# Graph network layers: encoded edges stored once as float32, and split into high and low parts in the message steps

**Trace summary.** The page is one execution under the profiler, slowest core; times in us unless marked ns, Lnnn a source line. Parts: engine busy times, 40 slices in busy tenths (PEclk is TensorE's granted clock), DMA queues, the critical chain, the costliest instruction groups (busy, mean ns, idle before and its releaser), DMA issues. The chain is left out here.

```text
span 4153.1 us, 96679 instructions
## 1 busy us (share of the span) xinstructions
PE 3291.8 (79%) x24491; PEld 2885.3 (69%) x24491; DVE 2519.4 (61%) x7055; ACT 1634.3 (39%) x3645; POOL 1419.2 (34%) x1419
## 2 busy tenths in 40 slices
PE   0445869888885499999649999965999996199788
PEld 0123548666564299999629999962999995199666
DVE  5712452448876666666566666656666665698543
ACT  0001436114443155555315555531555553176000
POOL 0400000003222166666316766631676673000000
PEclk9655569989997799999879999987999998599889
DMA  0000239446663277777327777732777773221334
GB/s 25 0 1 36 110 111 293 162 144 221 225 221 134 73 215 215 212 215 213 105 82 214 213 214 214 213 95 88 214 213 214 213 214 89 62 88 59 128 128 158
DMA packets 376607, 627.93 MB, mean 151 GB/s; under 512 B 54768, under 2 KB 217051, under 8 KB 376407
## 3 DMA queue, kind: packets, MB, share of 16 engines
q1 hardware_dynamic: 308052, 419.28, 32.9%
q0 software_dynamic: 61280, 167.27, 13.0%
q10 hardware_dynamic: 7200, 40.50, 2.4%
HBM read 514.92 MB, written 111.93 MB: 151 GB/s over the span
## 5 line engine op out<-in xcount | busy, mean ns | idle before, releaser
L1398 POOL DMA_INDIRECT l_msg_got<-send_rows,l_msg_idx x1272 | 1216.4, 956 | 801.6 <-issue 527.2
L1493 PE MATMUL l_msg_ps<-l_w,l_msg_hid_t 128*128 128x128 f32 x4992 | 657.8, 274 | 0.0
L1533 ACT ACTIVATE l_msg_hid_t<-l_msg_ps 128x512 f32<-128x512 f32 x627 | 374.9, 598 | 646.6 <-PE l_msg_ps L1484 645.6
L1493 PEld LDWEIGHTS l_msg_ps<-l_w,l_msg_hid_t 128*128 128x128 f32 x4992 | 610.6, 191 | 0.0
L1478 PE MATMUL l_msg_ps<-l_msg_edge,l_we_h 128*128 128x256 f32 x2508 | 603.3, 303 | 0.0
L1426 DVE TENSOR_TENSOR l_msg_msg_b<-l_msg_ps,l_b 128x256 f32<-128x256 f32 x624 | 264.9, 425 | 327.3 <-PE l_msg_ps L1493 323.6
L1174 PE MATMUL l_spread_ps<-l_spread_parts,l_spread_at 125*125 125x384 bf16 x2500 | 432.7, 332 | 27.6 <-DMA l_spread_at<-a_cols 22.7
L1439 DVE TENSOR_TENSOR l_agg<-l_agg,l_msg_ps_a 125x256 f32 x627 | 263.9, 421 | 292.4 <-issue 291.8
L1478 PEld LDWEIGHTS l_msg_ps<-l_msg_edge,l_we_h 128*128 128x128 f32 x2508 | 433.1, 190 | 0.0
L1525 ACT CAST l_msg_near<-l_recv_hl 125x512 fp32r x630 | 390.6, 620 | 94.3 <-issue 36.8
L1472 PE MATMUL l_msg_ps<-ident,l_msg_got 128*128 128x128 f32 x2508 | 379.5, 273 | 48.8 <-DMA l_msg_got<-send_rows,l_msg_idx 48.8
(11 more groups left out here) (312 smaller groups left out, 5213.8 us busy)
## 6 DMA issues: line engine op xcount, KB each, us to landing
l_msg_edge<-edges SPq DMA_DIRECT2D x636, 256.0 KB
l_spread_at<-a_cols SPq DMA_DIRECT2D x75, 800.0 KB, 4.3
edges<-encode_both SPq DMA_DIRECT2D x114, 512.0 KB, 2.9
l_msg_rel_b<-rel_rows SPq DMA_DIRECT2D x636, 64.0 KB
encode_raw<-in_edge_attr SPq DMA_DIRECT2D x228, 128.0 KB, 2.2
l_msg_got<-send_rows,l_msg_idx POOLq DMA_INDIRECT x1272
a_cols<-l_spread_at ACTq DMA_DIRECT2D x25, 800.0 KB, 8.2
a_rows<-count_a_sb ACTq DMA_DIRECT2D x25, 782.0 KB, 3.3
```

Of the source, the lines that this page charges most:

```text
L1398: pool.indirect_dma_start(got[m][:, h, :], None, p_dram, bass.IndirectOffsetOnAxis(ap=idx[m][:, h:h + 1], axis=0)).then_inc(gathered[m], 16)
L1493: ins = nc.tensor.matmul(ps2[q][:, h, 0:D], hid_t[q][:, c, h * 128:(h + 1) * 128], M.w2[:, c, :], start=(c == 0), stop=(c == 1))
L1533: nc.scalar.activation(hid_t[q][:, :, :], ps1[q][:, :, :], ACT.Relu).then_inc(relu1, 1)
```

**Timings so far.**

| | before |
|---|---|
| time, median of 3 runs | 4152.72 us (4151.05 to 4153.01) |
| the profiled execution: time | 4154.84 us |
| the profiled execution: span | 4153.1 us |
| TensorE busy | 3291.8 us (79%) |
| VectorE busy | 2519.4 us (61%) |
| ScalarE busy | 1634.3 us (39%) |
| mean granted clock of TensorE | 0.88 |

**Task.**

```python
n = _layer_norm(jax.nn.gelu(nodes @ w_node + b_node), ln_n_scale, ln_n_offset)
e = _layer_norm(jax.nn.gelu(edges @ w_edge + b_edge), ln_e_scale, ln_e_offset)
for l in range(NUM_LAYERS):
    x = jnp.concatenate([n[senders], n[receivers], e], axis=-1)
    m = jax.nn.relu(x @ msg_w1[l] + msg_b1[l])
    m = jax.nn.relu(m @ msg_w2[l] + msg_b2[l])
    agg = jax.ops.segment_sum(m, receivers, num_segments=N)
...
```

**Change tried.** The encoder's result is copied from PSUM as plain float32 and stored once, half the bytes. The two bias products become one: the high part lies in row 0, the low part in row 32 and zeros between them, so one product over 33 rows adds both. In the message steps the edges are loaded as float32; ScalarE rounds them to the high part, right after its ReLU, and VectorE subtracts for the low part, behind the one-hot columns. TensorE's edge products wait for that subtraction and no longer for the load. The float32 tile has four buffers, the split one has two.

```diff
--- before.py
+++ after.py
@@ -789,23 +789,23 @@
...
-        wt, bias = p.sb("wt", [D, D]), p.sb("bias", [1, B, D])
-        bias_h, bias_l, ones = p.sb("bias_h", [1, B * D], F32R), p.sb("bias_l", [1, B * D], F32R), p.sb("ones", [1, 128], F32R)
+        wt, bias = p.sb("wt", [D, D]), p.sb("bias", [33, B, D])
+        bias_h, bias_hl, ones = p.sb("bias_h", [33, B * D], F32R), p.sb("bias_hl", [33, B * D], F32R), p.sb("ones", [33, 128], F32R)
...
-        both = [p.sb(f"both{m}", [128, B, 2, D], F32R) for m in four]
+        encoded = [p.sb(f"encoded{m}", [128, B, D]) for m in four]
...
             sp.dma_start(wt[:, :], w_edge).then_inc(consts, 16)
-            for b in range(B):
-                sp.dma_start(bias[:, b, :], b_edge.rearrange("(a n) -> a n", a=1)).then_inc(consts, 16)
+            sp.wait_ge(bias_split, 1)
+            for row in (0, 32):
+                for b in range(B):
+                    sp.dma_start(bias[row:row + 1, b, :], b_edge.rearrange("(a n) -> a n", a=1)).then_inc(consts, 16)
...
             def store(c, m, n):
-                at_least(sp, low_ready, c + 1)
-                sp.dma_start(edges[:, bass.ds((c * B).value, B), :, :].rearrange("p b c d -> p (b c d)"),
-                             both[m][:, :, :, :].rearrange("p b c d -> p (b c d)").bitcast(F32)).then_inc(stored[m], 16)
+                at_least(sp, ready, c + 1)
+                sp.dma_start(edges[:, bass.ds((c * B).value, B), :].rearrange("p b d -> p (b d)"),
+                             encoded[m][:, :, :].rearrange("p b d -> p (b d)")).then_inc(stored[m], 16)
...
-                for part in (bias_l, bias_h):
-                    nc.tensor.matmul(ps_lin[b][:, :, :].rearrange("p k d -> p (k d)"), ones[:, :], part[:, :],
-                                     start=part is bias_l, stop=False, skip_group_check=True)
+                nc.tensor.matmul(ps_lin[b][:, :, :].rearrange("p k d -> p (k d)"), ones[:, :], bias_hl[:, :],
+                                 start=True, stop=False, skip_group_check=True)
                 for k in range(B):
                     ins = nc.tensor.matmul(ps_lin[b][:, k, :], raw_t[b][:, k, :], wt[:, :], start=False, stop=k == B - 1,
                                            skip_group_check=True)
...
             def transpose_back(c, m, n):
                 b = m % 2
                 at_least(pe, norm_done, c + 1)
-                at_least(pe, low_ready, c - 1)
+                at_least(pe, ready, c - 1)
                 for k in range(B):
                     ins = nc.tensor.transpose(ps_out[b][:, k, :], normed[b][:, k, :], K.ident[:, :])
                 ins.then_inc(back, 1)
 
-            pe.wait_ge(consts, 16 * (B + 1))
-            pe.wait_ge(bias_split, 3)
+            pe.wait_ge(consts, 16 * (2 * B + 1))
+            pe.wait_ge(bias_split, 6)
             pipeline(pe, CHUNKS, [(1, transpose_in), (0, linear), (-2, transpose_back)])
...
-            def copy_high(c, m, n):
+            def copy_back(c, m, n):
                 b = m % 2
                 at_least(act, back, c + 1)
                 at_least(act, stored[m], n * 16)
-                nc.scalar.copy(both[m][:, :, 0, :], ps_out[b][:, :, :]).then_inc(high_ready, 1)
-            pipeline(act, CHUNKS, [(1, copy_in), (0, gelu), (-3, copy_high)])
+                nc.scalar.copy(encoded[m][:, :, :], ps_out[b][:, :, :]).then_inc(ready, 1)
+            pipeline(act, CHUNKS, [(1, copy_in), (0, gelu), (-3, copy_back)])
...
-            def take_low(c, m, n):
-                b = m % 2
-                at_least(dve, high_ready, c + 1)
-                nc.vector.tensor_tensor(both[m][:, :, 1, :], ps_out[b][:, :, :], both[m][:, :, 0, :].bitcast(F32), ALU.subtract).then_inc(low_ready, 1)
+
             flat = bias[:, :, :].rearrange("p k d -> p (k d)")
-            dve.wait_ge(consts, 16 * (B + 1))
-            nc.vector.tensor_copy(ones[:, :], K.ones[0:1, 0:128]).then_inc(bias_split, 1)
+            nc.vector.memset(bias[:, :, :], 0.0).then_inc(bias_split, 1)
+            nc.vector.tensor_copy(ones[:, :], K.ones[0:33, 0:128]).then_inc(bias_split, 1)
+            dve.wait_ge(consts, 16 * (2 * B + 1))
             nc.vector.tensor_copy(bias_h[:, :], flat).then_inc(bias_split, 1)
-            dve.wait_ge(bias_split, 2)
-            nc.vector.tensor_tensor(bias_l[:, :], flat, bias_h[:, :].bitcast(F32), ALU.subtract).then_inc(bias_split, 1)
-            pipeline(dve, CHUNKS, [(0, take_stats), (-3, take_low), (0, take_moments), (-1, normalise(0)), (0, take_variance),
-                                   (-1, normalise(1))])
+            dve.wait_ge(bias_split, 3)
+            nc.vector.tensor_copy(bias_hl[:, :], flat).then_inc(bias_split, 1)
+            dve.wait_ge(bias_split, 4)
+            nc.vector.tensor_tensor(bias_hl[32:33, :], flat[32:33, :], bias_h[32:33, :].bitcast(F32), ALU.subtract).then_inc(bias_split, 2)
+            pipeline(dve, CHUNKS, [(0, take_stats), (0, take_moments), (-1, normalise(0)), (0, take_variance), (-1, normalise(1))])
...
-        edge = [p.sb(f"edge{m}", [D, 2, 2, 128], F32R) for m in four]
+        edge_f = [p.sb(f"edge_f{m}", [D, 256]) for m in four]
+        edge = [p.sb(f"edge{q}", [D, 2, 256], F32R) for q in two]
...
                 if waits:
-                    at_least(sp, first, g - 3)
-                sp.dma_start(edge[m][:, :, :, :].rearrange("p t c l -> p (t c l)").bitcast(F32),
-                             edges[:, bass.ds((g * 2).value, 2), :, :].rearrange("p t c l -> p (t c l)")).then_inc(e_in[m], 16)
+                    at_least(sp, edge_low, g - 3)
+                sp.dma_start(edge_f[m][:, :], edges[:, bass.ds((g * 2).value, 2), :].rearrange("p t l -> p (t l)")).then_inc(e_in[m], 16)
...
                     at_least(dve, first, g - 1)
                 nc.vector.tensor_scalar(oh_t[q][:, :], rel_b[m][:, :], K.lane_f[:, 0:1], None, ALU.is_equal).then_inc(oht_ready, 1)
 
+            def edge_rest(g, q, m):
+                at_least(dve, edge_high, g + 1)
+                nc.vector.tensor_tensor(edge[q][:, 1, :], edge_f[m][:, :], edge[q][:, 0, :].bitcast(F32), ALU.subtract).then_inc(edge_low, 1)
+
...
@@ -1442,6 +1446,7 @@
                 q = k % 2
                 bias(g, q)
                 columns(g + 2, q, *nth(turn, k, 2), True)
+                edge_rest(g + 2, q, (k + 2) % 4)
                 rows(g + 2, (k + 2) % 4)
                 low_part(g, q)
                 w = window(dve, g - 1)
...
-                at_least(pe, e_in[m], n * 16 + 16)
+                at_least(pe, edge_low, g + 1)
                 for c in two:
                     out, cols = ps1[q][:, c, :], slice(c * 128, (c + 1) * 128)
                     for part, weights in ((1, M.we_h), (0, M.we_l), (0, M.we_h)):
-                        nc.tensor.matmul(out, weights[:, cols], edge[m][:, :, part, :], start=False, stop=False, skip_group_check=True)
+                        nc.tensor.matmul(out, weights[:, cols], edge[q][:, part, :], start=False, stop=False, skip_group_check=True)
                 at_least(pe, oht_ready, g + 1)
                 at_least(pe, near_ready, g + 1)
...
+            def edge_round(g, q, m, n, waits):
+                at_least(act, e_in[m], n * 16 + 16)
+                if waits:
+                    at_least(act, first, g - 1)
+                nc.scalar.copy(edge[q][:, 0, :], edge_f[m][:, :]).then_inc(edge_high, 1)
+
             def indices(g, m):
                 nc.scalar.copy(idx[m][:, :], K.sender[:, bass.ds((g * 2).value, 2)]).then_inc(idx_ready, 1)
 
@@ -1540,6 +1552,7 @@
             def step(g, k, turn):
                 q = k % 2
                 relu_hidden(g + 1, 1 - q)
+                edge_round(g + 2, q, *nth(turn, k, 2), True)
                 indices(g + 5, (k + 1) % 4)
                 receiver_rows(g + 2, q, True)
                 high_part(g, q)
...
-    edges = nc.dram_tensor("edges", (D, TILES, 2, 128), F32, kind="Internal").ap()
+    edges = nc.dram_tensor("edges", (D, TILES, 128), F32, kind="Internal").ap()
```

More of the change, by code:

```diff
@@ L805, in encode_edges @@
         ps_out = [p.ps(f"ps_out{b}", [128, B, D]) for b in two]
-        consts, powered, turned, copied, lin, gelued, moments, rooted, norm_done, back, high_ready, low_ready = (
+        consts, powered, turned, copied, lin, gelued, moments, rooted, norm_done, back, ready = (
             p.sem(n) for n in ("consts", "powered", "turned", "copied", "lin", "gelued", "moments",
-                               "rooted", "norm_done", "back", "high_ready", "low_ready"))
+                               "rooted", "norm_done", "back", "ready"))
         begun, chain, bias_split = p.sem("begun"), p.sem("chain"), p.sem("bias_split")
@@ L1345, in messages @@
         relu1, biased, high_ready, low_ready, banked = (p.sem(n) for n in ("relu1", "biased", "high_ready", "low_ready", "banked"))
-        idx_ready, begun, ended = p.sem("idx_ready"), p.sem("begun"), p.sem("ended")
```

(3 more changed lines are left out.)

**Outcome.** The kernel now needs 10.1% more time.

| | before | after |
|---|---|---|
| time, median | 4151.89 us | 4572.45 us |
| ratio | | 1.1007, 95% interval 1.0985 to 1.1028 |
| span of the profiled execution | 4153.1 us | 4563.0 us |
| mean granted clock of TensorE | 0.88 | 0.895 |

The change makes the kernel 10% slower. One of the four executions after took 6792 us, for a reason that nothing here shows: the median in the table is that of all four, the ratio is that without it, and the other three lie between 4564.7 and 4573.4 us (median 4571.52 us).

A forecast was written before the change was run, and what follows sets the result against it. TensorE was taken to bound the message steps. 4153 us before, +505 for messages and -50 for the encoder gave 4608; +15 for the clock gave 4623 us, range 4520 to 4740.

The forecast's parts named there:

- Order against load: Message steps: VectorE and ScalarE have room on average, but the order inside a group matters; no separate size.
- The message term: Message steps: a group grows from 2.75 to 3.56 us, 0.81 us more; 627 groups give about +505 us.
- The chain: Message steps: bias, columns, subtraction, then edge products, which begin 1.11 us after the bias instead of 0.30.
- the rest of the round: Message steps: from edge products to the next bias TensorE needs what it needed before, 2.75 - 0.30 = 2.45 us.
- The encoder's term: Encoder: dropping 0.67 us of VectorE and a 0.41 us bias product saves 0.45 us per chunk, 114 chunks, about -50 us.
- The clock: TensorE: holes in its work may lower its clock at times; +15 us added.
- The halved loads and stores: Message steps: halved edge loads give nothing, since no load is waited for.

**Why the prediction was right in direction and size, and which terms were mis-sized.**

**The main cause.** The kernel became 10% slower (4151.89 to 4572.45 us) because the low part of the edges is now made just in time. In each message step VectorE could subtract it only after its bias, and that bias waits for TensorE's second product; TensorE in turn waited for the subtraction before its next edge products. The weight loads of the edge products waited 0.69 us in each group, and 627 groups of 3.45 us instead of 2.75 us make about +439 us. With the same operations, but the low part taken ahead of the bias on VectorE and the high part rounded ahead of the ReLU on ScalarE, a group was back at 2.75 us and the kernel took 4125.25 us, less than before the change. With the order of the change kept and only TensorE's wait for the low part removed (the low product reading the high part again), it took 4120.03 us.

**Order against load.** The forecast said that VectorE has room on average and that the order inside a group decides. That held. One further VectorE operation in each step made the changed kernel 203 us slower (4775.8 us) when it stood ahead of the subtraction, and left it as it was (4565.17 us) when it stood behind the low part of the message. In the kernel with both operations of the split moved ahead, VectorE was busy for 77% of the message windows, more than the 61% of the slow kernel, with no loss.

**The message term, forecast +505 us, measured about +439 us.** The chain was right: bias, columns, subtraction, edge products. The forecast put 1.11 us between the bias and the edge products, and 1.07 us were measured: the subtraction took 0.42 us instead of 0.44, and the step from its end to the edge products, an estimate of 0.07 us that named no row, took 0.05. It took the distance before the change as 0.30 us from a single step, and the rest of the round as 2.45 us. In the step before that one, the same two rows lie 0.40 us apart, as the timeline of the kernel before shows, and the rest of the round after the change took 2.38 us.

```profile
1700.70 0.42 DVE L1426 TENSOR_TENSOR l_msg_msg_b<-l_msg_ps,l_b 128x256 f32<-128x256 f32 x1 [0.51 <-PE l_msg_ps L1493]
...
1701.10 0.36 PE L1478 MATMUL l_msg_ps<-l_msg_edge,l_we_h 128*128 128x256 f32 x1
```

A difference of 0.1 us in one row becomes 63 us over 627 groups. The mean of the 108 steps between 1600 and 1900 us of the kernel before is 0.37 us; with it the forecast's own 1.11 us give 0.74 us a group, about +464 us, much nearer to what was measured.

**The encoder's term, forecast -50 us, measured -27 us.** The forecast took 0.45 us for each of 114 chunks from two savings, a VectorE subtraction of 0.67 us and a bias product of 0.41 us. The chunks gave 0.24 us each (the last copy of the result starts at 1273.5 instead of 1300.3 us). The 0.41 us of the bias product are its recorded duration, and it overlapped with its neighbours. In the timeline before, 0.66 us lie between the first bias product and the products with the weights; after, with one product, 0.44 us:

```profile
1152.84 0.50 PE L857 MATMUL encode_ps_lin<-encode_bias_l,encode_ones 1*128 1x512 f32 x1
...
1153.18 0.39 PE L857 MATMUL encode_ps_lin<-encode_bias_h,encode_ones 1*128 1x512 f32 x1
...
1153.50 1.16 PE L860 MATMUL encode_ps_lin<-encode_wt,encode_raw_t 128*128 128x128 f32 x8
```

```profile
1102.73 0.50 PE L858 MATMUL encode_ps_lin<-encode_bias_hl,encode_ones 33*128 33x512 f32 x1
...
1103.16 0.97 PEld L861 LDWEIGHTS encode_ps_lin<-encode_wt,encode_raw_t 128*128 128x128 f32 x8 [0.25 <-issue]
1103.17 1.16 PE L861 MATMUL encode_ps_lin<-encode_wt,encode_raw_t 128*128 128x128 f32 x8
```

The difference is 0.22 us here, and 0.24 us in the mean of the chunks between 1000 and 1200 us (0.67 us in 57 chunks before, 0.43 us in 61 after); it is as large as all that a chunk gained. VectorE's 0.67 us seem to have brought little: between 1000 and 1200 us TensorE's wait for VectorE's normalised tile fell from 11.0 to 2.0 us, while its wait for the raw edges rose from 16.3 to 27.6 us. The first two lines below are the waits of TensorE before, the last two those after. The granted clock also differs a little there, 0.98 before and 1.00 after between 1100 and 1200 us. How the 0.24 us of a chunk divide between the two savings and the clock was not tried apart.

```profile
PE encode_ps_in L849 <- DMA encode_raw<-in_edge_attr: 16.3, 31, 1.0
PE encode_ps_out L869 <- DVE encode_normed L938: 11.0, 32, 1.0
```

```profile
PE encode_ps_in L851 <- DMA encode_raw<-in_edge_attr: 27.6, 54, 1.0
PE encode_ps_out L870 <- DVE encode_normed L939: 2.0, 10, 0.3
```

**The clock, forecast +15 us.** Holes in TensorE's work were expected to lower its clock at times. They did not: the granted clock is 1.00, which is 2.4 GHz, in the message windows, also in those of the second and the third round (2300 to 3000 and 3200 to 3500 us), although 20% of them have no weight load. The Trainium skill, "TensorE: Matmul & The Clock Gate", Part 1, names two levels, the full one while the engine is kept busy and half of it when it has been idle; these windows stay at the full one.

**The halved loads and stores.** They were forecast to give nothing in the message steps, since no edge load was waited for there. The order of operations alone brought back the 2.75 us of before, with TensorE busy throughout, so the smaller load adds nothing visible to the period. The 4120 to 4125 us of the kernels without the wait lie 27 to 32 us below before, about the encoder's 27 us.

**The sum.** Part of the nearness of 4623 us to 4572 us is luck: the message term was about 66 us and the clock's 15 us too high, and the encoder's saving, 23 us too large, took some of that back.

**What to carry to other kernels.**

An operand made on the way has to be placed by when its reader wants it, not by which engine has room: put it in the producer ahead of whatever waits for the reader itself, or the two engines take turns. Look for such a ring by following one step of the timeline from one wait to the next until it closes; the sum of its legs is the period. Price an operation on the ring by the distance to the start of the next one, and only the last, whose end the other engine waits for, by its full duration; here bias and columns counted 0.34 and 0.26 us, the subtraction 0.42 us. Take the legs from several steps, since every 0.1 us counts once for each group.

**What the runs showed of the hardware that was not expected.**

Back to back on VectorE, subtractions of 128x256 float32 last 0.42 us by their records but start 0.33 us apart (1701.61 and 1701.94), and the latter is what 627 of them cost on the path (203 us in all). The Trainium skill, "VectorE: DVE Perf Modes", section "The TRN2 errata — SBUF-src ops pay a fixed extra latency per instruction", has two formulas: (N + 151) / 0.96 for a float32 operation on two tensors, by which an estimate for 256 columns is 424 ns, and (58 + N) / 0.96, by which it is 327 ns and which the section holds to be too low for the duration of one operation. The trace agrees with the first as the duration and with the second as the distance between starts.

A product over 33 rows, mostly zeros, lasts as long by its records as one over a single row: mean 519 ns between 800 and 1020 us, and 528 ns before for the first of the two, in the row below. The ends of matmuls are modelled in these records, so this is a reading of the records; that the merge cost TensorE nothing shows in the starts, since the products with the weights follow 0.43 us after the first bias product instead of 0.67 us.

```profile
L857 PE MATMUL encode_ps_lin<-encode_bias_l,encode_ones 1*128 1x512 f32 x36 | 19.0, 528 | 0.0
```
